# Issuing the weight casts after the first projections' weight loads instead of at the kernel's start

### What does this kernel compute?

```python
x = x + attn(layernorm(x), Wq, bq, Wk, bk, Wv, bv, Wo, bo)
#   attn: summary = mean over chunks of 64 tokens of the whole sequence
#         q = x @ Wq + bq;  k, v = summary @ Wk + bk, summary @ Wv + bv
#         out = softmax(q k^T / 8, causal over chunks) v @ Wo + bo
x = x + ffn(layernorm(x), wqkv, q_scale, k_scale, wo, ln_g, ln_b, w1, b1, w2, b2)
#   ffn, for l in 0, 1:
#         q, k, v = split(shift_token(x) @ wqkv[l])     1024 -> 3 x 512
#         x = x + local_attention(rotary(q), rotary(k), v) @ wo[l]
#         a, g = split(norm(shift_token(x)) @ w1[l] + b1[l])   1024 -> 2 x 2730
#         x = x + (a * gelu(g)) @ w2[l] + b2[l]                2730 -> 1024
```

### Which lines change?

The call that issues the casts moves from ahead of the first VectorE instruction to behind the issues of the Wq and Wo loads, ahead of the LayerNorm of phase 2's first group. `tok_wpc0`, which nothing reads, goes.

```diff
@@ -451,9 +451,6 @@
                     tk = bd.inc("wpc", g.dma_start(
                         out=w2b_sp[l][r:r + rw, :],
                         in_=w2_d[l][r:r + rw, :]), 16)
-        bd.GP(p0_wcast)
-        tok_wpc = ("wpc", bd.counts["wpc"])
-        tok_wpc0 = tok_wpc
 
         def p0_init(v):
             bd.wait(v, tok_cld)
@@ -885,6 +882,8 @@
 
         tok_wq = stream_w(Wq_d, wA, "wq")
         tok_wo = stream_w(Wo_d, wB, "wo")
+        bd.GP(p0_wcast)
+        tok_wpc = ("wpc", bd.counts["wpc"])
 
         p2_groups = groups(R_OUT)
         if dev is not None and dev.startswith("x2g"):
```

### What did one profiled run look like?

How to read it: one execution, slowest core, us unless ns; L and a number is a source line. 1 busy time by engine, 2 the same in 40 slices (tenths; PEclk the granted TensorE clock), 3 DMA queues, 4 the chain that set the end, 5 groups by cost and what they waited for, 6 DMA issues and landing times.

```text
span 9304.8 us, 69754 instructions; the slowest of 8 cores (9243.4 to 9304.8 us)
## 1 busy us (share of the span) xinstructions
PE 3158.3 (34%) x13385; PEld 1315.2 (14%) x13385; DVE 2256.1 (24%) x4885; ACT 2994.8 (32%) x3389; POOL 461.8 (5%) x830
## 2 busy tenths in 40 slices
PE   0023333233332222222225686333221212126565
PEld 0001111110111111111112233211101110102222
DVE  0154333333322222222221111111222222221110
ACT  0142222244453333333332232344333333332121
POOL 0011000100000000000000000000000000000000
PEclk9997656555555555555557888555555555557776
DMA  9613001111010000000003554200000000013453
GB/s 109 90 45 57 35 19 37 44 41 39 24 33 2 24 2 25 3 24 24 2 17 94 117 110 101 66 14 21 6 24 2 24 2 25 1 41 70 91 98 65
DMA packets 596937, 388.38 MB, mean 42 GB/s; under 512 B 484533, under 2 KB 521653, under 8 KB 595086
## 3 DMA queue, kind: packets, MB, share of 16 engines
q1 hardware_dynamic: 550894, 234.72, 10.5%
q0 software_dynamic: 45632, 149.19, 8.3%
HBM read 352.08 MB, written 132.37 MB: 52 GB/s over the span
## 4 chain that ended last, share of the span: by engine, by line
PE 29%; ACT 25%; issue 15%; DVE 14%; DVEq 5%; DMA 5%; another core or an unknown queue 4%; SPq 1%; POOL 1%; ACTq 0%; POOLq 0%
PE pb L2008 7%; ACT L1783 4%; ACT L1745 4%; PE pb L2062 3%; ACT kband L1745 3%; DMA wA<-w1b 3%; DVE stat_s L1733 3%; PE pb L1797 3%; DVEq L230 2%; PE pQ L1772 2%; ACT pcm L1783 2%; DVE so L1720 2%; PE pb L1703 2%; PE pb L1468 2%
## 5 line engine op out<-in xcount | busy, mean ns | idle before, releaser
L2008 PE MATMUL pb<-xgb,wA 128*128 128x512 bf16 (+2 forms) x3520 | 815.8, 397 | 465.2 <-DMA wA<-w1b 427.2
L1745 ACT ACT_TABLE_LOAD x304 | 390.0, 1283 | 1694.3 <-DVE stat_s L1733 1694.3
L1772 PE MATMUL pQ<-identb,kband 128*128 128x128 bf16 x1520 | 210.3, 303 | 1686.6 <-DVE kband L1761 1686.6
L514 ACT ACT_TABLE_LOAD x264 | 338.7, 1283 | 1198.1 <-DMA xfr<-xf 578.5
L2026 ACT ACT_TABLE_LOAD x220 | 282.3, 1283 | 1250.7 <-PE pb L2008 1235.2
L1783 ACT ACT_TABLE_LOAD x304 | 390.0, 1283 | 576.7 <-PE pQ L1772 576.7
L1720 DVE SCALAR_TENSOR_TENSOR so<-pb,maskt 128x512 f32<-128x512 f32 x304 | 210.3, 692 | 1257.1 <-PE pb L1705 1257.1
L1797 PE MATMUL pb<-pcm,vI 128*64 128x128 bf16 x1520 | 246.8, 286 | 731.0 <-ACT pcm L1783 731.0
L2008 PEld LDWEIGHTS pb<-xgb,wA 128*128 128x128 bf16 (+1 forms) x3520 | 353.4, 106 | 927.4 <-issue 707.7
L526 PE MATMUL pb<-xbr,onescol 128*1 128x512 bf16 (+2 forms) x264 | 148.9, 564 | 827.2 <-POOL xbr L505 820.5
L1772 PEld LDWEIGHTS pQ<-identb,kband 128*128 128x128 bf16 x1520 | 138.1, 131 | 1854.7 <-issue 1854.7
(11 more groups left out here) (163 smaller groups left out, 5242.3 us busy)
## 6 DMA issues: line engine op xcount, KB each, us to landing
wA<-w1b SPq DMA_DIRECT2D x420, 256.0 KB, 3.6
w1b<-w1i POOLq DMA_DIRECT2D x8, 2730.0 KB, 196.8
mid_sp<-fsp POOLq DMA_DIRECT2D x72, 256.0 KB, 6.3
xfr<-mid_sp SPq DMA_DIRECT2D x72, 256.0 KB, 5.7
xfr<-xf SPq DMA_DIRECT2D x64, 256.0 KB, 5.5
xfr<-xw SPq DMA_DIRECT2D x48, 256.0 KB, 8.0
x_sp<-fsp POOLq DMA_DIRECT2D x48, 256.0 KB, 6.6
xfr<-x_sp SPq DMA_DIRECT2D x48, 256.0 KB, 4.3
```

What stands on the lines that cost most here:

```text
L514: tk = bd.inc("ln_sq", sc.activation(out=xsq[c % 2][:, 0:w], in_=xf32_bufs[c][1], func=AF.Square))
L1745: tk = bd.inc("expf", sc.activation(out=pn[:, 0:640], in_=so[:, 0:640], func=AF.Exp, bias=stat[:, h:h + 1], accum_out=zcol[:, h:h + 1]))
L1772: i = t.transpose(pbf[0][:, 128 * j:128 * (j + 1)], pn[:, 128 * j:128 * (j + 1)], ident)
L2008: i = t.matmul(bank[0:wdt, 0:gw], ws[:, wdt * c:wdt * (c + 1)], xgb[c][:, slot * 513:slot * 513 + gw], start=(c == 0), stop=(c == NCHUNK - 1))
```

### How long did it take before?

| what | value |
|---|---|
| time, median of 2 runs | 9277.3 us (9274.55 to 9280.06) |
| profiled execution, its own time | 9306.32 us |
| span of the slowest core (core 5) | 9304.8 us |
| spans of the 8 cores | 9243.4 to 9304.8 us |
| busy share of PE, ACT, DVE, POOL | 34%, 32%, 24%, 5% |
| DMA busy share, slices 1 to 4 of 40 | 9, 6, 1, 3 tenths |
| granted TensorE clock, core 5 | 0.624 |

### Faster or slower?

Faster: a run takes 1.1% less time than it did.

The changed kernel took 9215.23 us (median of 11 runs, 9139.99 to 9273.62); the kernel before, run beside it, 9292.11 us (median of 10), 77 us more. The ratio, which is estimated over the fast runs and is not the quotient of these two medians, is 0.9886 with a 95% interval of 0.9841 to 0.9932: 63 to 148 us less (0.0068 and 0.0159 of 9292 us). The gain is clear of the noise and under 2%. The profiled execution of the changed kernel took 9150.51 us, its slowest core, core 5, 9149.0 us.

What follows compares the result with a forecast made beforehand. Where the change acts, the prediction took the kernel to be bound by DMA, not by an engine. Its terms summed as 9277 - 372 + 22 + 182 = 9109 us, given as 9110 us, with a range of 9020 to 9200 us.

Steps and rivals of the forecast that it cites:

- The constants land at 15 us, and all up to the casts comes 372 us earlier: At the kernel's start: all 19 constant loads landed at 15 us, everything up to the Wo issue 372 us earlier.
- GpSimd issues the casts ahead of the first LayerNorm, for 22 us: Before the outer attention's first LayerNorm: issuing the moved casts on GpSimd pays back 22 us of the gain.
- The first group's masks (8 packets for each engine, 23 us) come in time: First group, beside the casts: mask loads of 8 x 2.9 = 23 us should still come in time for their tiles.
- The second group's load takes 64 x 3.0 = 192 us and costs 182: Second group's activation load, started at 580 us: 64 packets per engine, 192 us, landing near 772 us, costing 182 us.
- Slower, if the hardware queue got no turn beside the casts: Third tile's mask waits some 286 us, leaving 64 us gain; casts stretched by 100 us give about 9310 us; no chance given.
- Nothing waits later: After the second group's load: no further cost, as the layers need the cast weights over a thousand microseconds after.

### Why was the prediction right or wrong?

**The main cause.** Freed from the casts, the kernel starts 375.5 us earlier (first VectorE instruction at 11.46 us instead of 387.00), but the casts now run beside phase 2, and the second group's activation load pays with 203.5 us: 217.1 us from issue to first use instead of 13.6. The DMA engines take one packet of the load for one of the casts (232 and 233 in 50 us), and a cast packet is some 20 KB on average. That this is the mechanism is shown three times. With four of the load's eight transfers left out it took 114.3 us. With all the casts made in packets of about 5 KB it took 70.5 us, and the kernel then 0.9761 of the time before instead of 0.9886. And with the casts left at the start, but issued only after the constants had landed, VectorE started at 12.11 us, yet the next load, that of the first activations, took 241 us, and the kernel 0.9975 of the time before.

The forecast was 9110 us, a gain of 168 us, with a range of 9020 to 9200 us. By the measured ratio the 9277.3 us of before become 9172 us, inside it; the changed kernel's median as timed, 9215.23 us, lies above it, beside 9292.11 us for the kernel before. The trace has 127 us (second group's start, 940.61 us before and 813.68 after), the timed ratio 63 to 148 us. Direction and mechanism were right, the gain was put too high: the forecast gain lies above the whole measured interval.

- *The constants land at 15 us, and all up to the casts comes 372 us earlier.* Right: 375.5 us at VectorE's start, 370.3 us at the end of phase 1. The 5 us between went into phase 1's own eight loads, about 0.6 us slower each than before.
- *GpSimd issues the casts ahead of the first LayerNorm, for 22 us.* Right: the gain fell from 370.3 to 350.5 us, 19.8 us.
- *The first group's masks (8 packets for each engine, 23 us) come in time.* Wrong. A tile takes 19 us; the third and fourth came 24 and 34 us after the one before, some 20 us too late in all. Each is issued two tiles ahead, some 37 us, but the third mask needed about 41 us from issue to first use (486 to 528 us), and the fourth, issued at 505 us behind it in the same queue, 57 us. A mask is 9 packets for each engine, its 128 rows and 16 tiny ones, and the 18 of the two took 76 us, 4.2 us each and not 2.9.
- *The second group's load takes 64 x 3.0 = 192 us and costs 182.* Undersized: 217 us, cost 203.5. The turn of 3.0 us was right: from 597 to 808 us 1119 packets of the load went through 16 engines, 70 each in 211 us. The number of turns was wrong. The eight transfers have, besides their 1024 rows, 128 tiny packets (a quiet load of the same kind: 1154 packets in the window, 129 of them under 512 B), 72 for each engine instead of 64, and 72 x 3.0 = 216 us. The cast packets of that division, 132 for each engine in 385 us, were counted from the trace with their tiny ones, the load's from its rows without them.
- *Slower, if the hardware queue got no turn beside the casts: the third mask would then wait until they end.* It did not: it was used at 527.71 us, some 280 us before their end.
- *Nothing waits later.* True for the changed kernel: the gap of 125 to 128 us stays up to 5 ms. It was true only because the long load hid the write of the first group's result, which stands behind the casts in their queue: with cast packets of about 5 KB VectorE idled 56 us for that write.

The masks (20 us, the gap's fall from 350.5 to 330.5) and the load's size (203.5 - 182 = 21.5 us) make up the 41 us between 168 and 127; the two other differences, 1.7 us less at the start and 2.2 us less for the issues, nearly cancel.

### What carries over to other kernels?

In these runs the background casts disturbed the loads by the size of their packets, not by their bytes. So count the packets that the loads beside such a transfer need for each engine, in a trace and with the tiny ones that each transfer adds, and multiply by the mean time of one background packet. Moving the bulk away from the start pays only where few packets of other queues are waited for beside it; otherwise the wait moves along with it. Here cutting the packets down from about 20 to 5 KB, on top of the new place, doubled the gain (0.9761 instead of 0.9886 of the time before). Packets of 2 to 3 KB instead held the issuing engine for 395.5 us and gained nothing. And the writes that share the casts' queue need a buffer to spare.

### What did the runs show of the hardware?

- Large contiguous DRAM-to-DRAM casts went in packets of 41.94 MB / 2112 = 19.9 KB of output on average, tiny ones included. From 435 to 485 us of the changed kernel 95 of 300 packets were under 512 B, and the other 205 carried 27.6 KB each. The Trainium skill, page "DMA: Bandwidth & Descriptors", section "SWDGE vs HWDGE vs iDMA", gives 4096 B as the preferred bound of a packet; the measured ones are on average five times that, and access patterns that break the contiguous run made them 5 KB.
- GpSimd stood for 395.5 us in its DMA issues after 38 transfers that come to about 15,500 packets by their rows and ranges, and not at all with some 7500 or with 2112. What limit lies between, no run shows.
- The loads of activations and masks had, besides their rows, one tiny packet for each of the 16 engines and each transfer: 1024 + 128 packets for eight transfers, and 288 for two masks of 128 rows (486 to 562 us of the changed kernel).
- A 128 x 64 mask of 16 KB took 41 us beside the casts and the one behind it 57, and single rows of 4 KB 7 to 12 us instead of 1.6.
- Cast throughput hardly depended on the packets: 5.43 MB of output in 50 us, 109 GB/s, with packets of 18 KB (750 to 800 us of the changed kernel), 10.61 MB in 100 us, 106 GB/s, with packets of 5 KB (450 to 550 us), and 39.10 MB in 400 us, 98 GB/s, with packets of 2.4 KB (436 to 836 us).
